# Attention prologue on Trainium2: w_q loaded second and split by ScalarE and VectorE, queries of the first half batch first

## The edit

w_q is issued second of all loads, right behind x; R and w_r come behind it and the small loads. ScalarE makes the high part of w_q in two halves (each half's blocks read once and written twice), and VectorE makes the low part half by half in place of GpSimd. TensorE transposes x and w_q first, then the small tensors and R. The eight queries of the first half batch are placed ahead of and between the fold jobs, before h is transposed; odd ones (`query_act`) are emptied by ScalarE. The rounding of w_k moves from VectorE to ScalarE. The kept lines:

```diff
@@ -37,9 +37,9 @@
-    SETUP = 11
+    SETUP = 8
...
-    TOKEN_SLOT = SETUP + 3
+    TOKEN_SLOT = SETUP + 6
@@ -68,16 +68,20 @@
-        first, second = sorted(KEYS[0]), KEYS[1]
+        first, second = sorted(KEYS[0])[:NC], KEYS[1]
+        q = [("query_act" if c % 2 else "query", (0, c)) for c in range(NC)]
...
-        slots[SETUP + 1] += TOKENS[:2] + FOLD[:2] + first[:1] + FOLD[2:3] + first[1:2] + FOLD[3:] + first[2:at_start]
+        slots[SETUP + 1] += q[:2]
+        slots[SETUP + 2] += q[2:4] + FOLD[:1] + q[4:5] + FOLD[1:2]
+        slots[SETUP + 3] += q[5:6] + FOLD[2:3] + q[6:7] + FOLD[3:] + q[7:] + TOKENS[:2]
+        slots[SETUP + 4] += first[:at_start]
...
-            slots[SETUP + 2].append(job)
+            slots[SETUP + 5].append(job)
...
-                slots[SETUP + 2].append(rest.pop(0))
-        slots[SETUP + 3] += rest + values[:EARLY_VALUES]
-        slots[SETUP + 4] += values[EARLY_VALUES:MID_VALUES]
+                slots[SETUP + 5].append(rest.pop(0))
+        slots[SETUP + 6] += rest + values[:EARLY_VALUES]
+        slots[SETUP + 7] += values[EARLY_VALUES:MID_VALUES]
@@ -106,7 +110,7 @@
-    ON_ACT = ("tokens", "fold", "val", "key")
+    ON_ACT = ("tokens", "fold", "val", "key", "query_act")
@@ -322,9 +326,14 @@
-        def twice(tile, k):
...
-            return tile.rearrange("m (a r d) -> m a r d", r=2, d=D)[:, :, k, :]
+        def twice(tile, part):
...
+            return tile.rearrange("m (a r d) -> m a r d", r=2, d=D)[:, NB // 2 * part:NB // 2 * (part + 1), :, :]
...
+        def repeated(tile, part):
...
+            blocks = tile.rearrange("m (a d) -> m a d", d=D)[:, NB // 2 * part:NB // 2 * (part + 1), :]
+            return blocks.unsqueeze(2).to_broadcast([128, NB // 2, 2, D])
@@ -379,13 +388,13 @@
-            sp.dma_start(R_tok, R).then_inc(R_loaded, 16)
...
-            sp.dma_start(wr_raw, w_r).then_inc(wr_loaded, 16)
+            sp.dma_start(wq_raw, w_q).then_inc(wq_loaded, 16)
...
+            sp.dma_start(R_tok, R).then_inc(R_loaded, 16)
+            sp.dma_start(wr_raw, w_r).then_inc(wr_loaded, 16)
...
-            sp.dma_start(wq_raw, w_q).then_inc(wq_loaded, 16)
@@ -494,10 +503,6 @@
-            pool.wait_ge(wq_high, 2)
-            for k in range(2):
-                nc.gpsimd.tensor_tensor(twice(wq_lo[:, :], k), wq_raw.rearrange("m (a d) -> m a d", d=D),
-                                        twice(wq_hi[:, :].bitcast(F32), k), ALU.subtract).then_inc(wq_split, 1)
@@ -566,6 +571,10 @@
+                    if kind == "query_act":
+                        g, c = what
+                        last = nc.scalar.activation(query_cols(g, c), ps.rearrange("k (q s b) -> k q s b", q=2, s=XR),
+                                                    ACT.Identity, bias=u1s[:, n + 1:n + 2], scale=SHRINK)
@@ -620,34 +629,44 @@
+            block_program(-1, range(SETUP, SETUP + 1))
...
+            act.wait_ge(wq_loaded, 16)
+            for part in range(2):
+                nc.scalar.activation(twice(wq_hi[:, :], part), repeated(wq_raw, part), ACT.Copy).then_inc(wq_high, 1)
...
+            act.wait_ge(small_done, 1)
+            nc.scalar.activation(u1s[:, :], psum[:, 2, 16:16 + NH], ACT.Copy, scale=SHRINK)
+            for n in range(NH):
+                nc.scalar.activation(u2_wide[0:D, n, :], psum[0:D, 2, 24 + n:25 + n].to_broadcast([D, 128]), ACT.Copy, scale=SHRINK)
+            for half in range(2):
+                last = nc.scalar.activation(mask_i[HALF * half:HALF * (half + 1), :],
+                                            psum[0:SEG, 2, 32:160].rearrange("i (p z) -> i z p", z=2)[:, half, :], ACT.Copy)
+            last.then_inc(small_copied, 1)
...
-            nc.scalar.activation(RT, psum[:, 2, 0:R.shape[0]], ACT.Copy).then_inc(RT_copied, 1)
-            block_program(-1, range(SETUP, SETUP + 1))
+            nc.scalar.activation(RT, psum[:, 3, 0:R.shape[0]], ACT.Copy).then_inc(RT_copied, 1)
...
+            act.wait_ge(wqT_done, 1)
+            nc.scalar.activation(wqT[:, 0:4, :], psum[:, 0, :].rearrange("k (c m) -> k c m", c=4), ACT.Copy).then_inc(wqT_copied, 1)
...
+            act.wait_ge(small_copied, 1)
+            block_program(-1, range(SETUP + 1, SETUP + 2))
...
-            act.wait_ge(wqT_done, 1)
-            nc.scalar.activation(wqT[:, 0:4, :], psum[:, 0, :].rearrange("k (c m) -> k c m", c=4), ACT.Copy).then_inc(wqT_copied, 1)
...
-            act.wait_ge(small_done, 1)
-            for n in range(NH):
-                nc.scalar.activation(u2_wide[0:D, n, :], psum[0:D, 2, 24 + n:25 + n].to_broadcast([D, 128]), ACT.Copy, scale=SHRINK)
-            nc.scalar.activation(u1s[:, :], psum[:, 2, 16:16 + NH], ACT.Copy, scale=SHRINK)
-            for half in range(2):
-                last = nc.scalar.activation(mask_i[HALF * half:HALF * (half + 1), :],
-                                            psum[0:SEG, 2, 32:160].rearrange("i (p z) -> i z p", z=2)[:, half, :], ACT.Copy)
-            last.then_inc(small_copied, 1)
-            block_program(-1, range(SETUP + 1, SETUP + 2))
-            for k in range(2):
-                nc.scalar.activation(twice(wq_hi[:, :], k), wq_raw.rearrange("m (a d) -> m a d", d=D), ACT.Copy).then_inc(wq_high, 1)
+            block_program(-1, range(SETUP + 2, SETUP + 3))
...
+            act.wait_ge(wk_loaded, 16)
+            nc.scalar.activation(in_key_order(wk_hi[:, :]), key_order(wk_raw), ACT.Copy).then_inc(wk_high, 1)
+            block_program(-1, range(SETUP + 3, SETUP + 5))
...
-            block_program(-1, range(SETUP + 2, FIRST + GROUPS))
+            block_program(-1, range(SETUP + 5, FIRST + GROUPS))
@@ -803,19 +822,23 @@
+            for part in range(2):
...
+                dve.wait_ge(wq_high, part + 1)
+                nc.vector.tensor_tensor(twice(wq_lo[:, :], part), repeated(wq_raw, part), twice(wq_hi[:, :].bitcast(F32), part),
+                                        ALU.subtract).then_inc(wq_split, 1)
...
+            dve.wait_ge(wqT_done, 1)
+            nc.vector.tensor_copy(wqT[:, 4:8, :], psum[:, 1, :].rearrange("k (c m) -> k c m", c=4)).then_inc(wqT_copied, 1)
+            block_program(-1, range(SETUP + 1, SETUP + 2))
...
-            dve.wait_ge(wqT_done, 1)
-            nc.vector.tensor_copy(wqT[:, 4:8, :], psum[:, 1, :].rearrange("k (c m) -> k c m", c=4)).then_inc(wqT_copied, 1)
...
-            dve.wait_ge(wk_loaded, 16)
-            nc.vector.tensor_copy(in_key_order(wk_hi[:, :]), key_order(wk_raw)).then_inc(wk_high, 1)
-            block_program(-1, range(SETUP + 1, SETUP + 2))
+            block_program(-1, range(SETUP + 2, SETUP + 5))
@@ -942,10 +965,12 @@
-                    if kind == "query":
+                    if kind in ("query", "query_act"):
...
-                        pe.wait_ge(wq_split, 2)
+                        if what == (0, 0):
+                            copied(TOKENS[2])
...
+                        pe.wait_ge(wq_split, 1 + 2 * c // NC)
@@ -1038,26 +1063,28 @@
+            block_program(-1, range(SETUP, SETUP + 1))
...
+            pe.wait_ge(wq_loaded, 16)
+            for c in range(NC):
+                last = nc.tensor.transpose(psum[:, c // 4, 128 * (c % 4):128 * (c % 4 + 1)], wq_raw[:, 128 * c:128 * (c + 1)], ident[:, :])
+            last.then_inc(wqT_done, 1)
...
+            pe.wait_ge(small_loaded, 4 * 16)
+            nc.tensor.transpose(psum[:, 2, 16:16 + NH], u1_rows, ident[0:NH, 0:NH])
+            nc.tensor.transpose(psum[0:D, 2, 24:24 + NH], u2_rows[:, 0:D], ident[0:NH, 0:NH])
+            nc.tensor.transpose(psum[0:SEG, 2, 32:160], mask_tok, ident[:, :]).then_inc(small_done, 1)
...
-            nc.tensor.transpose(psum[:, 2, 0:NR], R_tok, ident[0:NR, 0:NR]).then_inc(RT_done, 1)
-            block_program(-1, range(SETUP, SETUP + 1))
+            nc.tensor.transpose(psum[:, 3, 0:NR], R_tok, ident[0:NR, 0:NR]).then_inc(RT_done, 1)
+            block_program(-1, range(SETUP + 1, SETUP + 2))
...
-            pe.wait_ge(wq_loaded, 16)
-            for c in range(NC):
-                last = nc.tensor.transpose(psum[:, c // 4, 128 * (c % 4):128 * (c % 4 + 1)], wq_raw[:, 128 * c:128 * (c + 1)], ident[:, :])
-            last.then_inc(wqT_done, 1)
...
-            pe.wait_ge(small_loaded, 4 * 16)
-            nc.tensor.transpose(psum[:, 2, 16:16 + NH], u1_rows, ident[0:NH, 0:NH])
-            nc.tensor.transpose(psum[0:D, 2, 24:24 + NH], u2_rows[:, 0:D], ident[0:NH, 0:NH])
-            nc.tensor.transpose(psum[0:SEG, 2, 32:160], mask_tok, ident[:, :]).then_inc(small_done, 1)
-            block_program(-1, range(SETUP + 1, SETUP + 2))
+            block_program(-1, range(SETUP + 2, SETUP + 5))
```

More of the change, by code:

```diff
@@ L1039, in _ @@
                 nc.tensor.matmul(psum[:, 7, 0:128], ident[:, :], ident[:, :], start=True, stop=True)
-            pe.wait_ge(R_loaded, 16)
-            nc.tensor.transpose(psum[:, 2, 0:NR], R_tok, ident[0:NR, 0:NR]).then_inc(RT_done, 1)
             block_program(-1, range(SETUP, SETUP + 1))
[L1045 to L1049, removed]
```

(8 more changed lines are left out.)

## The program it belongs to

```python
h = jnp.concatenate([mem, x], axis=1)
q, k, v = x @ w_q, h @ w_k, h @ w_v            # split into heads
r = R[-total:] @ w_r
ac = jnp.einsum('bhid,bhjd->bhij', q + u1, k)
bd = jnp.einsum('bhid,bhjd->bhij', q + u2, r)[:, :, i_idx, shift_idx]
s = jnp.where(causal, ac + bd, 0.0) / d ** 0.5
s = jnp.where(s == 0.0, -jnp.inf, s)
p = softmax(s) * att_mask
y = (p @ v).reshape(b, seg_len, nh * d) @ mlp_w + x
out = (y - mean(y)) / sqrt(var(y) + 1e-05) * ln_gamma + ln_beta
```

## Where the time went without the edit

| | us |
|---|---|
| median of 3 runs (lowest to highest) | 216.65 (215.56 to 219.07) |
| the profiled execution's own time | 216.23 |
| its span on the slowest core (core 2; all cores 209.7 to 214.4) | 214.4 |
| TensorE busy | 192.6 (90%) |
| VectorE busy | 145.2 (68%) |
| ScalarE busy | 122.5 (57%) |
| GpSimd busy | 59.4 (28%) |

### Profiler output for the unedited kernel

How to read it: one execution, slowest core, us unless ns; L and a number is a source line. 1 busy time by engine, 2 the same in 40 slices (tenths; PEclk the granted TensorE clock), 3 DMA queues, 4 the chain that set the end, 5 groups by cost and what they waited for, 6 DMA issues and landing times.

```text
span 214.4 us, 6956 instructions; the slowest of 8 cores (209.7 to 214.4 us)
## 1 busy us (share of the span) xinstructions
PE 192.6 (90%) x2776; PEld 162.8 (76%) x2776; DVE 145.2 (68%) x271; ACT 122.5 (57%) x403; POOL 59.4 (28%) x114
## 2 busy tenths in 40 slices
PE   7769999999798999999899999779999598899990
PEld 6668898966586897888688888558898487678880
DVE  1126677974889899687575899466839968866404
ACT  2127832032666879966542565997727578978400
POOL 2004092000005243222022034422222365554301
PEclk9999999999999999999999999999999959999997
DMA  4999099867986981599997493886991388774100
GB/s 102 173 296 181 26 336 348 179 223 225 307 288 153 215 201 44 171 305 268 286 277 209 147 243 118 218 238 195 227 216 31 103 200 214 178 154 96 34 0 24
DMA packets 65435, 39.94 MB, mean 186 GB/s; under 512 B 35436, under 2 KB 56188, under 8 KB 65404
## 3 DMA queue, kind: packets, MB, share of 16 engines
q1 hardware_dynamic: 65404, 39.51, 69.3%
HBM read 22.19 MB, written 17.30 MB: 184 GB/s over the span
## 4 chain that ended last, share of the span: by engine, by line
PE 62%; DMA 11%; issue 9%; DVE 7%; ACT 4%; POOL 2%; SPq 2%; POOLq 0%; DVEq 0%; ACTq 0%
PE psum L835 12%; PE psum L837 10%; PE psum L836 10%; PE psum L990 6%; PE psum L965 6%; PE psum L854 6%; PE psum L978 5%; DMA kT<-in_w_q 4%; PE psum L916 3%; DMA pos_dram<-pos_out 3%; ACT prob L599 3%; DVE qT L713 2%; DMA val_in<-val_dram 2%; DMA val_dram<-val_out 2%; POOL prob L516 1%
## 5 line engine op out<-in xcount | busy, mean ns | idle before, releaser
L599 ACT ACTIVATE prob<-prob,shift 128x128 f32<-128x128 f32 x128 | 49.7, 395 | 5.9 <-POOL shift L523 5.9
L713 DVE TENSOR_SCALAR qT<-psum,u1s 128x512 f32<-128x512 f32 x32 | 34.4, 1119 | 6.3 <-PE psum L837 6.0
L516 POOL TENSOR_TENSOR prob<-prob,weight 128x512 f32<-128x512 f32 x32 | 33.3, 1042 | 2.5
L571 ACT ACTIVATE kT<-psum 128x512 f32<-128x512 f32 x32 | 19.1, 597 | 23.7 <-PE psum L837 22.9
L765 DVE TENSOR_TENSOR prob<-psum,pos_in 128x512 f32<-128x512 f32 x32 | 22.0, 687 | 13.5 <-PE psum L965 9.4
L511 POOL TENSOR_TENSOR weight<-inverse,mask_i 128x4 f32<-128x4 f32 x32 | 6.4, 201 | 75.3 <-DVE inverse L782 75.1
L696 DVE TENSOR_TENSOR pos_out<-psum,u2r 128x320 f32<-128x320 f32 (+3 forms) x32 | 18.9, 591 | 10.9 <-PE psum L837 7.5
L580 ACT ACTIVATE probT<-psum 128x512 f32<-128x512 f32 x32 | 19.0, 593 | 12.7 <-PE psum L978 12.7
L990 PE MATMUL psum<-probT,val_in 128*64 128x64 f32 x512 | 22.7, 233 | 3.8 <-issue 1.5
L965 PEld LDWEIGHTS psum<-kT,qT 64*64 64x64 f32 x1024 | 18.8, 139 | 9.3 <-issue 5.5
L599 ACT ACTIVATION_READ_ACCUMULATOR prob<-prob,shift 128x1 f32 x128 | 24.9, 195 | 0.0
(11 more groups left out here) (90 smaller groups left out, 349.2 us busy)
## 6 DMA issues: line engine op xcount, KB each, us to landing
pos_dram<-pos_out SPq DMA_DIRECT2D x32, 256.0 KB, 3.4
val_dram<-val_out SPq DMA_DIRECT2D x32, 256.0 KB, 4.6
pos_in<-pos_dram SPq DMA_DIRECT2D x32, 256.0 KB, 5.7
val_in<-val_dram SPq DMA_DIRECT2D x32, 256.0 KB, 5.3
h_tok<-in_h SPq DMA_DIRECT2D x2, 512.0 KB, 7.3
mlp<-in_mlp_w SPq DMA_DIRECT2D x2, 512.0 KB, 14.8
x_tok<-in_x SPq DMA_DIRECT2D x2, 256.0 KB, 3.8
att<-in_w_r SPq DMA_DIRECT2D x1, 512.0 KB, 6.2
```

The source lines that it names most:

```text
L516: nc.gpsimd.tensor_tensor(p, p, weight[:, g % 4, :].unsqueeze(2).to_broadcast([128, GP, TOT]), ALU.mult).then_inc(prob_done, 1)
L599: last_exp = nc.scalar.activation(e, e, ACT.Exp, bias=shift[:, g % 4, p:p + 1], scale=EXP_SCALE, accum_out=total[:, g % 4, p:p + 1])
L713: last = nc.vector.tensor_scalar(query_cols(g, c), ps.rearrange("k (q s b) -> k q s b", q=2, s=XR), SHRINK, u1s[:, n + 1:n + 2], ALU.mult, ...
```

## Expected

The prediction took the setup's waits for weights, then TensorE's work, as the bound: 4.0 - 5.95 - 1.0 = -2.9 us, less 0.2 us for stalls, a 2.7 us net gain, giving 213.9 us, range 211.7 to 216.2.

## Timing with the edit

The kernel now needs 1.9% more time.

The change makes the kernel slower: a median of four executions of 223.06 us (220.71 to 224.57) against 217.55 us (four executions, 215.56 to 219.07) before; the ratio is 1.0193, 95% interval [1.0111, 1.0276], or 4.2 us. The prediction was 213.9 us.

What follows compares the result with a forecast made beforehand.

Steps and rivals of the forecast that it cites:

- the credit behind pos: Between pos and the value products: moving the eight queries away saves 5.95 us of TensorE and 1 us of VectorE's excess.
- 1 us of VectorE's excess: Behind pos: VectorE empties the queries in 7.72 us against TensorE's 5.95; 1 us of the difference delays TensorE through PSUM banks.
- pos 4.0 us later: End of the setup: with r products and queries now ahead of it, pos starts at about 28.5 us, 4.0 us later.
- 0.2 us of stalls: Setup: allowance of 0.2 us for TensorE's stalls at the first query, just after the transposes, and at the copies of r.
- w_q's landing: Start of the setup: w_q, second in the load queue, lands about where w_r did, near 7.8 us.
- the gain would reach the heads: First scores, which wait 2.33 us for pos_in: its load moves up with the value stores, so 2.7 us net arrives.
- the heads are unchanged: After the setup: the change leaves the heads as they were, so they should keep the 2.7 us net gain.
- The way to the slower side: Setup: ScalarE falls behind, keys wait for w_k's low part on GpSimd; some 4 us of stalls give 218 us.

## Looking back

### Why the prediction was wrong

**The main cause.** The change starts pos 4.5 us later (29.0 us for 24.5) and saves nothing behind it, so the kernel got 4.2 us slower (ratio 1.0193). From the first pos product to the fifth scores add (VectorE's add of a pos_in tile to a group's scores) it is 45.5 us before and 45.2 us after the change (means over the cores), though the change takes eight queries of TensorE work out of that stretch. The pos products first take TensorE some 12 us there; behind them the DMA traffic through DRAM sets the pace: pos stores, value stores, the next head's x and h, and the loads back. The decisive run left the eight queries out of the kernel before: TensorE reached the first value product 5.2 us earlier and the first pos_in load was issued 4.8 us earlier (43.1 us for 47.9), but that load then took 8.1 us to the first scores add instead of 4.0. The first scores came 0.8 us earlier (with pos 0.7 us later), and the time did not change (ratio 0.9977, interval [0.9915, 1.0039]).

**The step that failed** is the credit behind pos: "the 5.95 us of queries and 1 us of VectorE's excess are gone", 6.95 us in the sum. It is worth 0 to within 1.9 us (the low end of that interval, 0.85% of 218.45 us). TensorE's rows look full there, busy 6.00 and 5.96 us of the two 6 us stretches from 36 to 48 us, but the work filled time in which pos stores and the next loads drained. The Trainium skill, "Trainium Kernel Development and Optimization", section Performance Expectations, calls matmul busy time a bad metric for how close a kernel is to roofline, because matmuls are pipelined. This case adds another reason for care with it: a busy engine can be busy with work that nobody waits for.

Without that credit the rest of the prediction's sum, pos 4.0 us later and 0.2 us of stalls, is the 4.2 us that were measured. That it fits so well is luck: two of its terms, w_q's landing and the stalls, were off by some 2 us each, in opposite directions (below).

**That the gain would reach the heads, since pos_in's load moves up with the value stores,** failed with it. The first value product did come earlier, 41.3 us for 42.6, but the first scores add came at 55.9 us instead of 52.0. The first pos_in load did not move up: it was issued at 47.9 us in both kernels, and from there to the scores it took 8.1 us instead of 4.0. Without the queries in between, the value stores follow the pos stores and the loads of x and h at once (1.0 us behind the issue of the load of x, 6.6 before). Cutting those loads from 768 to 16 KB brought the first scores add back to 52.5 us, 4.5 us behind the issue of its load, and the fifth from 74.2 to 70.4 us. Moving them to later gave the first scores add back too (51.4 us) but only 2.1 us at the fifth (72.1 us); with pos_in ahead of the value stores besides, they were at 51.3 and 73.7 us. The queue had mostly changed its order.

**That w_q would land near 7.8 us** erred to the safe side: its transposes start at 6.1 us. The prediction counted 20.77 us of TensorE work from there to pos (11.25 us as before, 3.57 us of r products, 5.95 us of queries), so pos should have started at 26.9 us. It started at 29.0, so stalls took at least 2.1 us where 0.2 was taken off (more on cores like the slowest, where the r products took 2.01 us, for the 3.57 us of the core that the prediction was read from). h was transposed behind the last query; on the slowest core TensorE waited 1.68 us for VectorE's low part of h and then ran its next matmuls at a granted clock of 0.61 and 0.54 (24 to 26 and 26 to 28 us), with 0.43 us from one 512-column matmul to the next instead of 0.235: nine of them took 3.72 us, where the faster pace gives 2.1. That is mostly TensorE's lower level, 1.2 GHz, after a stretch (22 to 24 us) in which it was busy for 0.58 us of 2. It rose again while TensorE worked and was 1.00 from 28 to 30 us. The Trainium skill, "TensorE: Matmul & The Clock Gate", Part 1, says that the array is throttled by default and that activity releases it. The trace agrees on this core. On two others TensorE was busy for only 0.36 and 0.51 us of the same 2 us and kept 1.00; there pos started at 27.7 and 27.1 us, and at 29.1 to 30.7 us on the six cores whose clock fell. So the lower clock was some 1.6 to 2 us of pos's delay on those six. With h transposed four queries earlier pos started at 27.1 us in the mean and the ratio was 1.0009 [0.9932, 1.0087].

**Even the early w_q alone** bought nothing. With the queries put back behind pos and the rest of the change kept, pos started at 25.8 us, 1.3 us later than before the change (24.5 us; a profile of the kernel before with the queries left out, the same up to pos, had 25.2), and the ratio was 1.0077 [1.0013, 1.0140]. On the slowest core TensorE waited 2.0 us for w_r, 1.1 us for h and 2.1 us for w_k's low part instead of 1.43 us for w_r and 1.69 us for w_q, and ran the fold matmuls at a granted clock of 0.50.

**That the heads are unchanged** was right from the fifth scores add on: from there to the end the cores take 141.8 us in the mean before, and 141.6 to 142.7 us in the six kernels of the experiments. Ahead of it, the scores of the kernels with moved loads lost again much of what the first of them had won.

**The way to the slower side** (ScalarE falls behind, and the keys wait for w_k's low part on GpSimd) had the sign, not the cause. On the slowest core GpSimd had that low part at 21.0 us, and the keys, at 24.26 us, waited for the low part of h. Only where nothing else held the keys did the low part of w_k show: 2.1 us with the queries put back behind pos, 0.3 us with h transposed earlier.

What stays open: the time does not follow the start of pos, or the fifth scores add, in exact proportion. With the queries put back, pos was 1.3 us later and the fifth scores add 0.3 us earlier than before, and the ratio was 1.0077; with h transposed earlier they were 2.6 and 2.1 us later, and it was 1.0009. The intervals, some 0.6 to 0.8% each way, are too wide to tell more, and each milestone comes from one execution. The gain from cutting the next head's loads is shown by the milestones; by the time it is not (1.0048 [0.9947, 1.0149] against 1.0193 [1.0111, 1.0276]). Whether a setup with the queries first but pos at 24 us would gain anything was not tried.

### What to carry to other kernels

Before crediting work that is taken from in front of a consumer, ask what else that consumer waits for, and whether the work hid it: here the first scores waited for a load, and that load's data had to go through DRAM. Compare the issue times of such a load: here it was issued at the same time and landed 4 us later, which pointed at what was queued ahead of it. Where a stage's first product starts a long stream of stores, the start of that product can be what the end follows; work moved ahead of it is paid, and work taken from behind it may give nothing back. A shorter first wait is no proof either: look at the fifth group as well as the first.

### What was not expected of the hardware

TensorE's clock fell within the setup on some cores and not on others that ran the same program. Before the change five of the eight cores were granted 0.50 from 12 to 16 us, and three, the slowest among them, kept 1.00. After it, six cores were granted 0.50 to 0.71 in two neighbouring stretches of 2 us between 24 and 30 us, and two kept 1.00 and started pos some 2 us sooner. With h transposed four queries earlier, the two cores that were granted 0.50 from 10 to 18 us started pos at 30.3 us, the five at 1.00 at 25.5 to 26.0 us. With the queries back behind pos and w_q early, all eight cores were granted 0.50 from 14 to 16 us; on the slowest, TensorE was busy for 0.08 us of the 2 us from 8 to 10 us, was granted 0.50 from 13 to 18 us, and its sixteen fold matmuls took 5.68 us, where eight take 1.90 us at 1.00 on the slowest core before the change.

A transfer's latency grew with what was queued ahead of it: on the slowest cores the first pos_in load took 4.6 us from issue to use before the change, 7.0 us after (issued at 47.64 and 48.68 us, used at 52.25 and 55.69 us), and 5.0 us with the next head's loads cut to 16 KB (48.47 and 53.50 us).
